# A fold of partial sums on another engine, and table lookups spread over more blocks

**Profile.** One profiled execution on the slowest core, in us unless ns is written; L12 is line 12 of the kernel. 1 busy time (PEld: TensorE's weight loads), 2 busy tenths in 40 slices (PEclk: granted clock), 3 DMA queues, 4 the chain that ended last, 5 costly groups with the idle time before them and its releaser, 6 DMA issues.

```text
span 1781.0 us, 27137 instructions
## 1 busy us (share of the span) xinstructions
PE 1706.3 (96%) x6935; PEld 1294.4 (73%) x6935; DVE 1544.7 (87%) x4013; ACT 1482.6 (83%) x5364; POOL 1372.0 (77%) x1091
## 2 busy tenths in 40 slices
PE   0799999999999999999999999999999999999987
PEld 0577777777777777777777777777777777777765
DVE  2489898998999899899988989899998889989895
ACT  1588888888888888888888888888988888888873
POOL 7499967988688976999679986899769996666630
PEclk9999999999999999999999999999999999999988
DMA  4222221121122211222212211222122121111100
GB/s 101 76 71 62 65 73 62 60 76 64 60 68 70 64 64 72 65 63 70 69 61 66 76 63 60 69 76 62 61 72 67 58 72 67 57 65 72 38 1 1
DMA packets 78480, 113.18 MB, mean 64 GB/s; under 512 B 8802, under 2 KB 30626, under 8 KB 78323
## 3 DMA queue, kind: packets, MB, share of 16 engines
q1 hardware_dynamic: 70131, 107.23, 17.0%
q0 software_dynamic: 8192, 4.21, 2.4%
HBM read 103.16 MB, written 8.26 MB: 63 GB/s over the span
## 4 chain that ended last, share of the span: by engine, by line
PE 79%; DVE 7%; POOL 6%; issue 4%; ACT 4%; DMA 0%; DVEq 0%; POOLq 0%; ACTq 0%
PE g_ps L735 22%; PE g_ps L736 22%; PE g_ps L737 22%; PE c_ps L720 11%; DVE run L559 4%; POOL emb L322 3%; DVE run L567 2%; ACT scaled L429 2%; ACT g_ps L438 1%; POOL z L343 1%; POOL scaled L336 1%; POOL scaled L330 1%; PE c_ps L713 1%; POOL z_far L348 0%; PE xt_ps L705 0%
## 5 line engine op out<-in xcount | busy, mean ns | idle before, releaser
L735 PE MATMUL g_ps<-w_hi,p_hi 128*128 128x512 f32 x2048 | 913.8, 446 | 12.6 <-DVE run L559 5.0
L429 ACT ACTIVATE scaled<-g_ps,emb 128x128 f32<-128x128 f32 x3072 | 886.6, 416 | 46.6 <-PE g_ps L737 45.6
L737 PE MATMUL g_ps<-w_hi,p_lo 128*128 128x512 f32 x2048 | 804.1, 393 | 0.0
L736 PE MATMUL g_ps<-w_lo,p_hi 128*128 128x512 f32 x2048 | 803.6, 392 | 0.0
L438 ACT ACTIVATE g_ps<-g_ps,emb 128x128 f32<-128x128 f32 x2048 | 590.0, 385 | 168.8 <-PE g_ps L737 168.5
L559 DVE SCALAR_TENSOR_TENSOR run<-g_ps,emb,run 128x128 f32<-128x128 f32 x2048 | 575.9, 343 | 58.2 <-PE g_ps L737 20.7
L735 PEld LDWEIGHTS g_ps<-w_hi,p_hi 128*128 128x128 f32 x2048 | 385.9, 188 | 171.1 <-issue 59.5
L336 POOL TENSOR_TENSOR scaled<-scaled 128x512 f32<-128x512 f32 x256 | 345.0, 1348 | 190.9 <-ACT scaled L429 171.7
L736 PEld LDWEIGHTS g_ps<-w_lo,p_hi 128*128 128x128 f32 x2048 | 386.0, 188 | 130.8 <-issue 60.6
L567 DVE TENSOR_TENSOR run<-g_ps,run 128x512 f32<-128x512 f32 x512 | 352.2, 688 | 109.1 <-ACT g_ps L438 87.8
L737 PEld LDWEIGHTS g_ps<-w_hi,p_lo 128*128 128x128 f32 x2048 | 385.4, 188 | 84.3
(11 more groups left out here) (92 smaller groups left out, 435.6 us busy)
## 6 DMA issues: line engine op xcount, KB each, us to landing
z<-x_rows SPq DMA_DIRECT2D x252, 256.0 KB
x_here<-x_rows SPq DMA_DIRECT2D x63, 256.0 KB
z_far<-x_rows SPq DMA_DIRECT2D x63, 192.0 KB
x_rows<-xt SPq DMA_DIRECT2D x126, 64.0 KB
emb<-tbl,ids_sb POOLq DMA_INDIRECT x256
z<-W_top SPq DMA_DIRECT2D x2, 512.0 KB, 5.7
z<-w_a SPq DMA_DIRECT2D x1, 256.0 KB
z<-w_b SPq DMA_DIRECT2D x1, 192.0 KB
```

The lines of the kernel that those rows point to most:

```text
L429: last = act.activation(scaled[:, step % SCALED_BUFS, (at * HPB + j) * N2:(at * HPB + j + 1) * N2], ring(step, slot)[:, j * N2:(j + 1) * N ...
L735: pe.matmul(to, hi, w_hi, start=True, stop=False)
L736: pe.matmul(to, hi, w_lo, start=False, stop=False)
L737: pe.matmul(to, lo, w_hi, start=False, stop=True).then_inc(ready, 1)
```

**Old kernel.**

- time, median of 3 runs: 1781.24 us (1780.3 to 1783.62)
- profiled execution: its time, its span: 1782.76 us, 1781.0 us
- TensorE (PE) busy: 1706.3 us, 96%
- VectorE (DVE) busy: 1544.7 us, 87%
- ScalarE (ACT) busy: 1482.6 us, 83%
- GpSimd (POOL) busy: 1372.0 us, 77%
- granted TensorE clock, mean: 0.993

**Task.**

```python
e = jnp.stack([tbl_0[ids[:, 0]], ..., tbl_31[ids[:, 31]]], axis=1)      # 1024 x 32 x 32
prev = x0 = e
for W in (filter_0, filter_1):                                           # 128 outputs each
    z = jnp.einsum('bhd,bmd->bhmd', x0, prev)
    z = z.reshape(b, h * m, d)
    cur = jax.nn.relu(jnp.einsum('bpd,pn->bnd', z, W[0]))
    prev = cur
    outs.append(cur)
z = jnp.sum(jnp.concatenate(outs, axis=1), axis=-1)
h = jnp.concatenate([z, dense_ctx], axis=1)
h = jnp.maximum(h @ W_top1 + b_top1, 0.0)
h = jnp.maximum(h @ W_top2 + b_top2, 0.0)
y = h @ W_top3
```

**Patch.** The second halving of a group's partial sums moves from VectorE's queue to GpSimd's, in block 1 of the next group; the last group's stays on VectorE. The buffer of embedding rows holds three tiles where it held two. A tile's 32 lookups are issued one in each block, over 32 blocks, where they were issued in the first 20 blocks of the tile ahead (1 or 2 in each); those of tile 1 are spread over 24 blocks, the first four of them ahead of group 0. The count of landed rows is kept by the parity of the tile.

```diff
-LOOKUP_STEPS = (PER_TILE - 3) * STEPS
+EMB_BUFS = 3
+LAST_LOOKUP = (PER_TILE - 3) * STEPS - 1
+LOOKUPS = {}
+for tile in range(1, TILES):
+    for field in range(FIELDS):
+        at = (tile - 1) * PER_TILE * STEPS + LAST_LOOKUP - (FIELDS - 1 - field)
+        if tile == 1:
+            at = -STEPS + (LAST_LOOKUP + STEPS) * field // (FIELDS - 1)
+        LOOKUPS.setdefault(at, []).append((tile, field))
...
-JOIN_SLOT = [5, 21, 29]
+JOIN_SLOT = [5, None, 29]
+SECOND_FOLD_BLOCK = 1
...
-        emb = sb("emb", [P, 2, FIELDS, DIM])
+        emb = sb("emb", [P, EMB_BUFS, FIELDS, DIM])
...
+            def fold_runs(g):
+                runs = run[:, g % 2, :, :, :]
+                pool.wait_ge(runs_halved, g + 1)
+                pool.tensor_tensor(runs[:, :, 0, :], runs[:, :, 0, :], runs[:, :, 1, :], ALU.add)\
+                    .then_inc(layer2_ready, 1)
...
-                    if more and gt == 0 and c == 0:
-
-                        if tile == 0:
+                    if g >= 1 and c == SECOND_FOLD_BLOCK:
+                        fold_runs(g - 1)
+                    for tile, field in LOOKUPS.get(g * STEPS + c, []):
+
+                        if tile == 1 and field == 0:
                             pool.wait_ge(dense_t, 2)
                             pool.wait_ge(first_x_a, 3)
                             pool.wait_ge(first_x_v, 3)
-                        else:
-                            pool.wait_ge(ga_scaled, g * STEPS * A_BANKS)
-                            pool.wait_ge(added, g * STEPS * ACC_OPS)
-                    if more:
-                        start = FIELDS * (gt * STEPS + c) // LOOKUP_STEPS
-                        end = FIELDS * (gt * STEPS + c + 1) // LOOKUP_STEPS
-                        for field in range(start, min(end, FIELDS)):
-                            gather(tile + 1, field)
+                        if tile >= EMB_BUFS and field == 0:
+                            groups = (tile - EMB_BUFS + 1) * PER_TILE
+                            pool.wait_ge(ga_scaled, groups * STEPS * A_BANKS)
+                            pool.wait_ge(added, groups * STEPS * ACC_OPS)
+                        gather(tile, field)
...
                 if stage == 1:
+
                     dve.wait_ge(runs_halved, g + 1)
+                    dve.wait_ge(layer2_ready, g)
                     dve.tensor_tensor(runs[:, :, 0, :], runs[:, :, 0, :], runs[:, :, 1, :], ALU.add)\
                         .then_inc(layer2_ready, 1)
```

More of the change, by code:

```diff
@@ L158, in dlrm_tower @@
         wt2_sb = z[:, 0, 2:4, :].rearrange("p a (b n) -> p (a b) n", n=HID2)
-        h1 = [emb[:, :, :, :].rearrange("p t f d -> p (t f d)").rearrange("p (o b) -> p o b", b=HALF),
+        h1 = [emb[:, 0:2, :, :].rearrange("p t f d -> p (t f d)").rearrange("p (o b) -> p o b", b=HALF),
               z[:, 0, :, :]]
@@ L177, in dlrm_tower @@
         ident_ready = sem("ident_ready")
-        gathered = sem("gathered")
+        gathered = [sem("gathered_even"), sem("gathered_odd")]
         w0_zeroed = sem("w0_zeroed")
@@ L248, in scalar_of @@
             d, tile = step % DIM, step // DIM
-            return emb[:, tile % 2, slot * HPB + j, d:d + 1]
+            return emb[:, tile % EMB_BUFS, slot * HPB + j, d:d + 1]
         def ring(step, slot):
@@ L322, in gather @@
                 pool.indirect_dma_start(
-                    out=emb[:, tile % 2, field, :], out_offset=None, in_=tables[field],
+                    out=emb[:, tile % EMB_BUFS, field, :], out_offset=None, in_=tables[field],
                     in_offset=bass.IndirectOffsetOnAxis(ap=ids_sb[:, tile, field:field + 1].bitcast(U32), axis=0),
-                ).then_inc(gathered, 16)
+                ).then_inc(gathered[tile % 2], 16)
             def add_first(step):
@@ L357, in _ @@
                 gather(0, field)
-            pool.wait_ge(gathered, FIELDS * 16)
+            pool.wait_ge(gathered[0], FIELDS * 16)
             for steps in (slice(STEPS, 2 * STEPS), slice(2 * STEPS, DIM)):
@@ L361, in _ @@
             for g in range(-1, GROUPS):
-                tile, gt = max(g, 0) // PER_TILE, g % PER_TILE
-                more = g >= 0 and tile + 1 < TILES
                 for c in range(STEPS):
@@ L396, in copy_xe @@
             def copy_xe(tile):
-                act.wait_ge(gathered, (tile + 1) * FIELDS * 16)
+                act.wait_ge(gathered[tile % 2], (tile // 2 + 1) * FIELDS * 16)
                 act.wait_ge(xt_made, tile * PER_TILE - 1)
                 for steps in (slice(0, STEPS), slice(STEPS, DIM)):
-                    act.activation(xe[:, steps, :], emb[:, tile % 2, :, steps].rearrange("p f d -> p d f"), ACT.Copy)\
+                    act.activation(xe[:, steps, :], emb[:, tile % EMB_BUFS, :, steps].rearrange("p f d -> p d f"), ACT.Copy)\
                         .then_inc(xe_ready, 1)
@@ L489, in copy_first @@
                     .then_inc(first_x_a, 1)
-            act.wait_ge(gathered, FIELDS * 16)
+            act.wait_ge(gathered[0], FIELDS * 16)
             copy_first(0)
@@ L666, in _ @@
             dve.wait_ge(dense_t, 2)
-            dve.wait_ge(gathered, FIELDS * 16)
+            dve.wait_ge(gathered[0], FIELDS * 16)
             dve.tensor_copy(emb[:, 1, 0:FIELDS // 2, 0:STEPS], emb[:, 0, 0:FIELDS // 2, 0:STEPS]).then_inc(rows_wrapped, 1)
```

**Estimate beforehand.** The prediction took TensorE to set the loop's pace, with some 19 us lost to waits; about half back, some 9 us, gave 1772 us. Range 1761 to 1785 us, with 66% for faster.

**After the run.** Run time stayed within half a per cent, down by 0.34%.

The changed kernel takes 1776.41 us (median of 16 runs, 1772.75 to 1779.35) against 1782.32 us for the kernel before in the same runs: a ratio of 0.9966, with a 95% interval of 0.9958 to 0.9973. That is 5.9 us less.

A forecast was written before the change was run, and what follows sets the result against it.

The forecast's parts named there:

- TensorE as the pacer: In the loop, TensorE sets the pace: 456 matmuls in 110 us in its best stretch, busy for all of it.
- some 19 us lost to waits in the loop: From 160 to 1510 us TensorE runs 5517 matmuls where the best rate would give 5596: some 79 lost, 19 us.
- Takes the second fold, 1132 ns a group and 72.4 us in all, off VectorE: The change relieves VectorE, 90% busy in the best stretch, of 1132 ns a group, 72.4 us in all.
- So VectorE should catch up sooner: Relieved of the fold, VectorE recovers sooner after each hiccup; its late-freed ring banks cost 17.6 and 12.2 us of weight-load idle.
- It fits everywhere: GpSimd's lookup groups go from 24.3 to 23.1 us of some 26 us; light groups rise from 17.4 to 23.1 us.
- The crowded stretches get a little air: Where the matmul rate is lowest, GpSimd's lookups fall from 6.4 to four a group, 6.9 to 4.3 us.
- Half of 19 us: About half of TensorE's 19 us of loop waits comes back, some 9 us, giving 1772 us.
- The way to the other side: Block 1's fold delays GpSimd's additions, VectorE starts late, TensorE loses 0.1 to 0.2 us a group: near 1790 us; slower 16%.

**Why the prediction held in direction and range, and which of its steps missed.**

The prediction was 1772 us with a range of 1761 to 1785 us, some 9 us less than before; the gain is 5.9 us. TensorE as the pacer, and some 19 us lost to waits in the loop as nearly all there was to win, agree with the traces. The loop's 64 groups (4 steps each) last about 25.8 us in both kernels where nothing disturbs them, and most of the gain comes from three slow stretches that vanish. That the number came out near was luck in part: the prediction gave a reason to gain for each half of the change, and each half alone makes the kernel slower.

The main cause of the measured outcome: in the profiled executions the kernel before lost 9.8 us against the changed one in three stretches (near 340, 500 to 550 and 1360 to 1490 us of the span), and in the changed kernel those are gone. In the first two, VectorE's instructions with two SBUF inputs stood waiting for GpSimd's (a fold of 1.21 us took 2.76 us, one of 0.68 us took 2.40 us). In the last, GpSimd was full with lookups and was the whole chain for 57 us, 1366.5 to 1423.4 us, after it had stood still for 3.2 us between two lookups at 1333 us. That stall is in all three traces with the old lookups and in none of the five with the spread ones. Neither half of the change is a gain alone. The even lookups alone made 1835.3 us, since VectorE's fold and two other instructions then met a GpSimd addition in nearly every group (the fold 1668 ns on average for 680); with the fold merely moved behind the first one, the same work took 1799.5 us. The fold alone made 1808.2 us, GpSimd being full in the crowded groups (27 to 28.7 us for 25.8). With both, 1776.4 us.

Step by step:

- "Takes the second fold, 1132 ns a group and 72.4 us in all, off VectorE": mis-sized. The fold is 678 ns of work where nothing disturbs it; the other 454 ns, 29 us in all, were waits for GpSimd. VectorE's busy time fell by 48.5 us, and part of the waits went to other instructions (the addition to the total went from 733 to 1045 ns).
- "So VectorE should catch up sooner": this reason failed as a cause. With the fold removed from the kernel before altogether, VectorE had less to do and the kernel took 1791.7 us, 10 us more than with it. What counted in these runs is where in the group VectorE and GpSimd meet, more than VectorE's total.
- "It fits everywhere", GpSimd's 23.1 us of some 26 us: right where a tile's lookups are spread over 32 blocks (one block for each step). Without a fold on any engine, which leaves half of the partial sums out, the changed kernel took 1775.1 us, at most slightly less than with it. It fits less well in the first groups, where tile 1's lookups have only 24 blocks.
- "The crowded stretches get a little air": right in the combination only. By itself the spread costs 53 us, and the prediction did not see that an even schedule can fix the meetings at one place of the group, where an uneven one scatters them. In the last crowded stretch it was also not only air that was missing: the 3.2 us stall, which the prediction did not name, is about all that this tile took longer than the one before it (3.6 us).
- "Half of 19 us": about 11 us came back from group 8 to 55, so this term was close. The start was sized wrong: counted as a small gain, it was 5.2 us behind by group 8. Of this, 1.45 us stood at group 0 already and is within the spread of that mark over all eight profiles. For the other 3.8 us the fold on GpSimd is the suspect, as group 0 to 8 takes 210.1 us with it and 207.6 us without, in one trace each. With tile 1's lookups put back into 20 blocks the kernel took 1779.3 us, so the early lookups are not the cause.
- The way to the other side that the prediction named, the fold in block 1 delaying GpSimd's additions in every group, did not happen in the changed kernel. With the old lookups the fold on GpSimd did cost time, but only in the two to four crowded groups of a tile, where GpSimd had no room for it.

What stays open: why the meetings are dear with the even lookups alone (166 us of waits in VectorE's instructions with two SBUF inputs) and cheap with the whole change (44 us, against 60 before). The runs show that they are; none isolates what puts the two engines in step. Open too is what makes GpSimd stand for 3.2 us ahead of the 227th lookup under the old schedule.

**What to carry to other kernels.**

Before costing work moved between VectorE and GpSimd, compare the shortest and the mean duration of the instructions that read two SBUF operands: here the difference was waiting for the other engine, and when the instruction went, part of the waiting moved to others. An instruction's place in a repeating schedule can be worth more than its length: moving one fold of 0.68 us by 15 slots (a slot is the turn of one bank, 32 in a group) changed the time by 36 us, and removing it made one kernel slower. Two parts of a change that each look like a small gain have to be tried alone as well as together.

**What the runs showed of the hardware that was not expected.**

A VectorE instruction can lose to a GpSimd instruction whose record begins later. In the kernel with the even lookups alone the fold at 1012.52 us (2.02 us for 0.68) waited for the addition recorded from 1012.68 us, and in the kernel before the one at 339.40 us (2.76 us for 1.21) for the addition recorded from 339.77 us. The Trainium skill, SBUF — State Buffer, section "Who interferes with whom", says that whichever of the two issues first gets the shared ports and the other blocks. By the starts in the record these two cases do not follow that order, and the measurement decides; which moment counts is not shown.

A VectorE instruction with one SBUF input was caught too: the one that starts a tile's total takes 0.42 us undisturbed, and 1.40 us beside the GpSimd addition at 333.00 us of the kernel before. With the even lookups alone it took 1.31 to 1.36 us in seven of eight tiles.

A lookup on GpSimd is not free of it either. In the loop of the kernel before 62 of 224 lookups took more than 1.05 us, and each of them had a VectorE instruction with two SBUF inputs beside it. VectorE's second fold at 614.93 us of the kernel before ran its bare 0.68 us, and the lookup beside it took longer than its usual 0.99 us:

```profile
614.96 1.52 POOL L322 DMA_INDIRECT emb<-tbl,ids_sb  x1
```
